# Layer 1 of image 1 by an adding DMA on the stored strip, a third tap product in the late slots, and two changes of order

### What does this kernel compute?

```python
# layer 0: x = x + conv_block(group_norm(x))
xh = conv1x1(gn(x), w_in, b_in)                 # 128 -> 256 channels
kernels = mlp(mean(xh))                         # a 3x3 kernel for each image and channel
y = depthwise_conv3x3(xh, kernels)
y = y * tanh(softplus(y))                       # Mish
x = x + conv1x1(y, w_out, b_out)                # 256 -> 128 channels
# layer 1: x = x + relu(real(ifft(mix(fft(gn(x))))))
#          fft, mix and ifft are over channels: one 128x128 matrix and a bias
x = x + relu(M @ gn(x) + b)
```

### What does the change do?

Strips of image 1 are stored to the output as soon as layer 0 has finished them, in slots 3 to 18. From slot 19 on ReLU overwrites the strip in X, and a DMA issued by GpSimd adds that strip to the stored one in the output; GpSimd's own additions are gone. The place in X is free once the adding DMA has landed. Slots 19 to 31 now have three tap products (ScalarE) and two sums (GpSimd) where they had two and one, and VectorE 6 taps where it had 7. In TensorE's queue layer 1's second product stands ahead of the side's products; in ScalarE's queue the Mish of the taps stands ahead of the two side evacuations, in all slots. Unused helpers and the renamed semaphore's declaration are left out of the diff here.

```diff
@@ -35,7 +35,7 @@
 
 
 def summed(n):
-    return 1 if n == 0 else 3 if STATS_END <= n < LAG1 else 2
+    return 1 if n == 0 else 3 if n >= STATS_END else 2
 
 
 def side_width(n):
@@ -330,7 +323,7 @@
                 b, s = n // STRIPS, n % STRIPS
                 if n >= X_SLOTS:
                     m = n - X_SLOTS
-                    eng.wait_ge(stored[m % 4], 16 * (m // 4 + 1))
+                    eng.wait_ge(z_added[m % 4], 16 * (m // 4 + 1))
                 else:
                     eng.wait_ge(w2_low_ready, 4)
                     if n >= X_SLOTS - 2:
@@ -351,7 +344,9 @@
 
             def store(m):
                 b, s = m // STRIPS, m % STRIPS
-                eng.wait_ge(added, 2 * m + 2)
+                eng.wait_ge(x1_ready, 2 * m + 2)
+                if m >= 4:
+                    eng.wait_ge(stored[m % 4], 16 * (m // 4))
                 eng.dma_start(out[b, :, s * SP:(s + 1) * SP], strip(m)).then_inc(stored[m % 4], 16)
 
             for n in range(STRIPS):
@@ -363,13 +358,11 @@
                 load_stat(c)
 
             for n in range(N):
-                if n >= LAG1 + 1:
-                    store(n - LAG1 - 1)
+                if 3 <= n < STRIPS + 3:
+                    store(n - 3)
                 if STRIPS <= n + 3 < N:
                     load_x(n + 3)
 
-            for m in range(N - LAG1 - 1, N - STRIPS):
-                store(m)
             for s in range(STRIPS):
                 m = N - STRIPS + s
                 for c0, c1 in final_parts(s):
@@ -552,9 +546,10 @@
                 if m % STRIPS + t == 0:
                     eng.wait_ge(layer1_bias_ready, i + 1)
                 eng.wait_ge(layer1_mm, 2 * m + t + 1)
-                if m >= 1:
-                    eng.wait_ge(added, 2 * m + t - 1)
-                act(relu_z(t), psL, ACT.Relu, bias=lb[:, i % 2:i % 2 + 1]).then_inc(relu_done, 1)
+                if t == 0:
+                    eng.wait_ge(stored[m % 4], 16 * (m // 4 + 1))
+                    eng.wait_ge(x1_squared, m + 1)
+                act(half(m, t), psL, ACT.Relu, bias=lb[:, i % 2:i % 2 + 1]).then_inc(relu_done, 1)
 
 
             eng.dma_start(wm[:, 1, 0, 0:4 * C], dft).then_inc(consts_in, 16)
@@ -675,10 +670,10 @@
                     evacuate(n + 2, 1)
                 if m == 0:
                     relu(m, 0)
+                mish_taps(n)
                 if n + 2 < N:
                     for t in range(2):
                         evacuate_side(n + 2, t)
-                mish_taps(n)
                 if n == 0:
                     for q in stats:
                         stats_x(q)
@@ -692,7 +687,9 @@
             def left_relu(q):
                 m, t = LEFT[q]
                 eng.wait_ge(layer1_mm, 2 * m + t + 1)
-                act(left_z(q), left_bank(q), ACT.Relu, bias=lb[:, 0:1]).then_inc(relu_done, 1)
+                if t == 0:
+                    eng.wait_ge(stored[m % 4], 16 * (m // 4 + 1))
+                act(half(m, t), left_bank(q), ACT.Relu, bias=lb[:, 0:1]).then_inc(relu_done, 1)
 
             def last_squares(t):
                 eng.wait_ge(last_ready, t + 1)
@@ -955,10 +952,12 @@
                     product_b(n + 2, 1)
                 if m == 0:
                     layer1(m, 0)
+                if m >= 1:
+                    layer1(m, 1)
                 if n + 2 < N:
                     for t in range(2):
                         product_side(n + 2, t)
-                if m >= 0:
+                if m == 0:
                     layer1(m, 1)
                 if n >= 1:
                     product_out(n - 1, 1)
@@ -1329,9 +1328,14 @@
                     P.tensor_tensor(products[0], products[0], products[k],
                                     ALU.add).then_inc(base_summed if last else part_summed, 1)
 
-            def add(m, t, z):
-                eng.wait_ge(relu_done, 2 * m + t + 1)
-                P.tensor_tensor(half(m, t), half(m, t), z, ALU.add).then_inc(added, 1)
+            def add_z(m):
+
+                b, s = m // STRIPS, m % STRIPS
+                eng.wait_ge(relu_done, 2 * m + 2)
+                if m >= 4:
+                    eng.wait_ge(z_added[m % 4], 16 * (m // 4))
+                eng.dma_start(out[b, :, s * SP:(s + 1) * SP], strip(m),
+                              accum_op=ALU.add).then_inc(z_added[m % 4], 16)
 
             eng.wait_ge(cleared, 9)
             eng.wait_ge(valid_in, 16)
@@ -1355,8 +1359,7 @@
                 if 2 <= n < N - 2:
                     cast(n + 2)
                 if m >= 1:
-                    for t in range(2):
-                        add(m - 1, t, relu_z(t))
+                    add_z(m - 1)
                 if 1 <= n < N - 3:
                     high(n + 3)
                 if s == 11 and build:
@@ -1384,13 +1387,10 @@
                 slot(n)
 
             residual(N - 2, 1)
-            for t in range(2):
-                add(N - LAG1 - 1, t, relu_z(t))
-            for q, (m, t) in enumerate(LEFT):
-                if q == 5:
+            for m in range(N - LAG1 - 1, N - STRIPS):
+                if m == N - STRIPS - 1:
                     root("1", B - 1)
-                    eng.wait_ge(layer1_folded, B)
-                add(m, t, left_z(q))
+                add_z(m)
 
 
 # ---- launch: each core has two images; the other inputs are repeated ----
```

More of the change, by code:

```diff
@@ L185, in conv_preact_kernel @@
         relu_done = sem("relu_done")
-        added = sem("added")
+        z_added = [sem(f"z_added{j}") for j in range(4)]
         bn_done = sem("bn_done")
@@ L292, in taps_f32 @@
             return (taps0 if i == 0 else (wtmp[:], zt[:, 0:3 * C], w1f[:, 0:3 * C]))[u]
-        def relu_z(t):
-            return (zt[:], w1f)[t]
         def xh_bank(n, u):
@@ L312, in left_bank @@
             return (psB[:, 0, :], psB[:, 1, :], psY[:, 0, :], psY[:, 1, :], psL, psB[:, 0, :])[q]
-        def left_z(q):
-            return zl[:, q, :]
         def final_pair(s):
@@ L379, in _ @@
                 eng.wait_ge(stored[j], 16 * (N // 4 + (j == (N - 1) % 4)))
+                eng.wait_ge(z_added[j], 16 * (N - STRIPS) // 4)
                 eng.wait_ge(x_in[j], 16 * (N - STRIPS) // 4)
```

### Where does the old version spend its time?

How to read it: one execution, slowest core, us unless ns; L and a number is a source line. 1 busy time by engine, 2 the same in 40 slices (tenths; PEclk the granted TensorE clock), 3 DMA queues, 4 the chain that set the end, 5 groups by cost and what they waited for, 6 DMA issues and landing times.

```text
span 546.6 us, 7132 instructions; the slowest of 8 cores (543.5 to 546.6 us)
## 1 busy us (share of the span) xinstructions
PE 471.2 (86%) x2289; PEld 238.2 (44%) x2289; DVE 490.9 (90%) x590; ACT 392.6 (72%) x713; POOL 334.3 (61%) x232
## 2 busy tenths in 40 slices
PE   1119889999999999999998999999999999989795
PEld 0016555655555543444433444444444444433342
DVE  2779789999999999999999999999999999997375
ACT  1315598888888988878888777777777777736464
POOL 0602247777777777788877557777776777546200
PEclk9999899999999999999999999999999999999799
DMA  7993033232325611111111113333333333011387
GB/s 209 329 335 139 1 97 97 59 97 60 96 59 149 198 20 20 21 20 19 19 22 21 19 20 81 87 90 93 94 92 91 92 95 95 38 40 66 126 299 278
DMA packets 16821, 53.06 MB, mean 97 GB/s; under 512 B 2064, under 2 KB 2064, under 8 KB 16784
## 3 DMA queue, kind: packets, MB, share of 16 engines
q1 hardware_dynamic: 12384, 44.96, 24.8%
q0 software_dynamic: 4032, 7.34, 9.3%
q10 hardware_dynamic: 368, 0.30, 0.2%
HBM read 43.16 MB, written 16.78 MB: 110 GB/s over the span
## 4 chain that ended last, share of the span: by engine, by line
DVE 39%; issue 22%; PE 18%; ACT 14%; DMA 4%; SPq 2%; POOL 0%; DVEq 0%; ACTq 0%; POOLq 0%
DVE psY L1086 24%; DVE psS L1101 11%; PE psA L802 4%; DMA X<-in_x_dram 4%; PE psOL L858 4%; ACT xh L458 3%; ACT wm L515 2%; SPq L358 2%; PE psY L1001 2%; PE psOL L1001 2%; PE psB L1001 2%; ACT wm L508 1%; ACT ob L539 1%; ACT junk L548 1%; DVE w2p L1142 1%
## 5 line engine op out<-in xcount | busy, mean ns | idle before, releaser
L1086 DVE SCALAR_TENSOR_TENSOR psY<-xh,vectors,psY 128x1024 f32<-128x1024 f32 x184 | 236.1, 1283 | 1.1
L1101 DVE SCALAR_TENSOR_TENSOR psS<-side,vectors,psS 128x512 f32<-128x512 f32 (+1 forms) x256 | 184.3, 720 | 2.7 <-ACT psS L495 0.2
L1308 POOL TENSOR_TENSOR X<-X,ob 128x512 f32<-128x512 f32 x62 | 82.0, 1323 | 119.6 <-ACT ob L539 119.5
L858 PE MATMUL psOL<-wm,packed 128*128 128x512 f32 x252 | 121.2, 604 | 3.1 <-issue 3.0
L1329 POOL TENSOR_TENSOR zl<-zl 128x1024 f32<-128x1024 f32 x40 | 94.8, 2369 | 6.0 <-ACT zl L484 4.1
L802 PE MATMUL psA<-hi,w2p 128*128 128x512 f16 (+5 forms) x324 | 94.1, 358 | 0.0
L802 PE MATMUL psA<-hi,wa 128*128 128x304 f16 (+9 forms) x312 | 86.0, 316 | 0.0
L484 ACT ACTIVATE zl<-xh,vectors 128x1024 f32<-128x1024 f32 x64 | 69.9, 1141 | 8.7 <-DVE psY L1086 8.1
L1303 POOL TENSOR_TENSOR lo<-X,hi 128x1024 f16<-128x1024 f32 x32 | 68.1, 2131 | 3.1 <-ACT hi L575 3.1
L858 PEld LDWEIGHTS psOL<-wm,packed 128*128 128x128 f32 x252 | 46.4, 191 | 46.7 <-issue 41.6
L539 ACT ACTIVATE ob<-psOL,vectors 128x512 f32<-128x512 f32 x62 | 42.7, 688 | 22.0 <-PE psOL L858 21.8
(11 more groups left out here) (212 smaller groups left out, 750.9 us busy)
## 6 DMA issues: line engine op xcount, KB each, us to landing
X<-in_x_dram SPq DMA_DIRECT2D x48, 512.0 KB, 5.6
out_dram<-X SPq DMA_DIRECT2D x31, 512.0 KB, 3.2
hi<-in_x_dram POOLq DMA_DIRECT2D x28, 256.0 KB, 4.5
X<-in_w_t_dram SPq DMA_DIRECT2D x2, 640.0 KB, 20.8
X<-in_w_t_dram SPq DMA_DIRECT2D x2, 512.0 KB, 19.3
packed<-in_weights_dram SPq DMA_DIRECT2D x1, 640.0 KB, 20.2
out_dram<-X SPq DMA_DIRECT2D x2, 256.0 KB, 3.4
wm<-in_dft_dram ACTq DMA_DIRECT2D x1, 256.0 KB, 6.1
```

What stands on the lines that cost most here:

```text
L858: last = mm(out_bank(n, t), woutt[:, h, :], wm[:, n % 2, h, t * TP:(t + 1) * TP], start=(h == 0), stop=(h == 1))
L1086: V.scalar_tensor_tensor(out=rows_of(tap_y), in0=xh[:, 8 * j + dy:8 * j + dy + 8, dx:dx + W], scalar=kk[i % 2][:, TAPS + k:TAPS + k + 1], ...
L1101: V.scalar_tensor_tensor(out=side_y(n), in0=side[:, 8 * j + dy:8 * j + dy + 8, dx:dx + side_width(n)], scalar=kk[i % 2][:, k:k + 1], in1=s ...
L1308: P.tensor_tensor(half(n, t), half(n, t), ob[:, t, :], ALU.add).then_inc(x1_ready, 1)
```

### How long did it take before?

| | us |
|---|---|
| median of 3 runs | 548.23 (547.42 to 549.0) |
| the profiled execution | 548.62 |
| span of its slowest core | 546.6 |
| spans of the 8 cores | 543.5 to 546.6 |

### Faster or slower?

The kernel now needs 3.2% less time.

The changed kernel takes 530.54 us (529.55 to 531.13), the kernel before 547.83 us in the same comparison; the ratio is 0.9682, 95% interval 0.9656 to 0.9708. That is 17.3 us faster, where 10 us were forecast; the range given began at 531.

A forecast was written before the change was run, and what follows sets the result against it. VectorE was taken to bound slots 19 to 31, with TensorE next once a tap is gone. 548.2 - 7.8 (late slots) - 2.5 (earlier Mish) = 537.9; forecast 538 us, range 531 to 549.

The forecast's parts named there:

- 13 late slots: Slots 19 to 31, layer 1 of image 1 beside layer 0 of image 2: 0.6 us saved in each, 7.8 us.
- the earlier Mish: Taps' Mish ahead of the side evacuations: up to 0.9 us of each of 12 waits could go; 2.5 us counted.
- the order of the limits: In slots 19 to 31 VectorE sets the 14.01 us slot, TensorE is close behind and sets it next.
- the last slot: Slot 31, counted among the 13 at 0.6 us each; the end phase was to keep its pace.
- TensorE's floor: Slots 19 to 31: 14.01 us less TensorE's visible 0.60 us wait, 13.4 us at best.
- The rival: Loop through the freed strip: if the adding DMA took 9 us, slots of 15.0 us, 558 us total; slower given 0.14.

### Why was the prediction wrong?

The forecast was 538 us, from 548.2 less 7.8 us for 13 late slots and 2.5 us for the earlier Mish; the kernel takes 530.5 us. The direction and the order of the limits held; the sizes of the terms were too small, 7 us in all: the Mish order by 2.9 us, the late slots by 2.5, the last slot by 1.6.

**The main cause.** The third tap product, with layer 1's product in TensorE's wait, took the 12 slots 19 to 30 from 14.01 us to 13.21 us on average (168.15 to 158.48 us in all), and 2.2 us more from the end; the earlier Mish took 5.4 us from slots 0 to 18. With the third product alone taken back the kernel took 543.32 us, and its late slots 14.01 us again: 9.7 + 2.2 = 11.9 of the 17.3 us hang on that tap. With the Mish order alone on the kernel before, it took 543.33 us, 5.5 us less than before.

**The late slots were said to be bound by VectorE, with TensorE next: right.** From 350 to 455 us (length, then busy time of PE, PEld, DVE, ACT and POOL) the kernel before and the changed one have:

```profile
350.00:455.00 105.00, 100.27 (x423) 45.40 (x422) 104.18 (x113) 80.78 (x145) 74.16 (x53) 1.00 0.39 101
```

```profile
350.00:455.00 105.00, 105.00 (x449) 48.45 (x447) 102.35 (x113) 91.60 (x158) 84.60 (x55) 1.00 0.52 93
```

VectorE was busy for 104.18 of 105 us before; in the changed kernel TensorE is busy for 105.00. The parts work only together: with the adding DMA and both orders but two products, the gain in these slots is zero; with three products and layer 1's product in its old place it is 3.2 us (538.08 us in all), nearly all of it in three slots at the two ends of the stretch; with both it is 9.7 us. The forecast left VectorE about 12.7 us, a whole tap of 1.28 us less. Where VectorE alone sets the slot, it takes 12.96 us, 1.05 less: instructions that follow each other overlap a little, and the side products close up behind the missing tap. That did not matter while TensorE set the slot above it.

**The step that gave TensorE's floor as 14.01 - 0.60 = 13.4 us: mis-sized.** The 0.60 us is the idle time in front of the waiting matmul in the kernel before. It is counted from the modelled end of the matmul ahead, and matmuls overlap. Here are the two matmuls ahead of the one that waited, and that one:

```profile
367.36 0.27 PE L848 MATMUL psB<-lo,wb 128*128 128x260 f16 x1
367.47 0.27 PE L849 MATMUL psB<-hi,wb 128*128 128x260 f16 x1
368.35 0.29 PE L847 MATMUL psB<-hi,wb 128*128 128x260 f16 x1 [0.60 <-ACT xh L458]
```

Undisturbed, such matmuls start every 0.11 us; here the next one starts 0.88 us later: 0.77 us were lost, not 0.60. So the floor is 14.01 - 0.77 = 13.24 us, and slots 20 to 29 of the changed kernel take 13.26 on average; slots 19 and 30 take the 12.96 us of VectorE. That is 9.7 us for 12 slots where the forecast had 7.8 for 13.

**The last slot was counted as one more late slot, 0.6 us: too small.** From the first tap of slot 31 to the end the time fell from 63.55 to 61.34 us; with the third product taken back it is 63.57 us. From that first tap to the end of VectorE's last side product it fell from 17.27 to 15.42 us. Of these 1.85 us, 1.05 are the missing tap and 0.8 the first tap itself. Before, it ran beside a GpSimd addition, which the forecast did not consider; in the changed kernel it does not:

```profile
482.89 1.27 POOL L1308 TENSOR_TENSOR X<-X,ob 128x512 f32<-128x512 f32 x1 [2.58 <-ACT ob L539]
483.18 2.07 DVE L1086 SCALAR_TENSOR_TENSOR psY<-xh,vectors,zl 128x1024 f32<-128x1024 f32 x1
```

```profile
466.08 1.29 DVE L1085 SCALAR_TENSOR_TENSOR psY<-xh,vectors,zl 128x1024 f32<-128x1024 f32 x1
```

The rest of the 2.2 us comes after VectorE's last addition, where the last stores end 0.7 us sooner; why is not shown. When GpSimd keeps layer 1's additions, VectorE's last side product again comes at 15.42 us, but the end gains only 1.0 of the 2.2 us.

**The earlier Mish was given 2.5 of the 11.0 us that VectorE had waited for it: too small, and the main miss.** The reason, that TensorE and ScalarE are loaded as well, is a guess against a row: the row said that VectorE stood still and for whom. The 11.0 us are those of the slowest core; the median core waited 9.5 us. Done alone, the reorder left 3.3 us of the waits, so 6.2 us went on the median core, and the kernel took 5.5 us less, about 0.25 us in each of slots 1 to 18 on average and 1.0 us in slot 0. It was also counted as nothing in the late slots since none of the waits lay there. That was true of the kernel before, and false once VectorE had lost a tap: with the Mish order undone in the changed kernel the total rose by 9.0 us to 540.36, 3.0 of them from slot 19 on. Of the 3.0 us, 1.2 are one wait of VectorE for the Mish in slot 20 and 0.9 the first tap of slot 31, lengthened beside a GpSimd addition; the ten slots between lost 0.7 us in all.

**The rival, a loop over cast, adding DMA, load and cast, did not close.** It needed the adding DMA to land within 7.4 us; it landed in 6.9 us at the median, at the upper end of the estimate of 5 to 7, and the load behind it in 3.4 us. In the stretch from 320 to 465 us the cast waited for its load once:

```profile
POOL lo L1302 <- DMA X<-in_x_dram: 0.3, 1, 0.3
```

The margin was real but thin.

**That GpSimd's additions had to go to a DMA was never priced.** The kernel with the third product and both orders, but with GpSimd adding, took 536.39 us, still 12.4 us faster than before. The adding DMA brought the last 3.4 to 5.3 us. By the traces GpSimd had room for the second sum beside its additions. But these stand ahead of layer 0's addition in its queue and push it into VectorE's first tap, which reads two operands from SBUF: that tap took 1.29 us at the median with the DMA and 1.75 us without it, and the slot 13.41 us, the 12.96 of VectorE and 0.45 more.

### What carries over to other kernels?

Where a row says that the binding engine stands still for another engine's work, and that work sits behind something nobody needs yet, credit most of the wait (in this kernel 6.2 us of waits removed gave 5.5 us), not a quarter. Take an engine's floor from starts to starts of its instructions, not from idle times behind modelled ends. When a change takes work from the binding engine, ask again of every wait and every overlap how it will look beside the lighter engine, and look at the first and last slots of a stretch by themselves: here they took 12.96 us where the ones between took 13.26, and the parts' gains did not add.

### What did the runs show of the hardware?

An adding DMA of 512 KB from SBUF onto HBM, issued by GpSimd, landed in 6.9 us at the median, a plain store of that size in 3.0 us; GpSimd spent 0.86 us on its issue. The converting load of 256 KB behind it in GpSimd's queue took 7.6 us at the median in the late slots, where it had taken 5.1 without the adding DMAs.

VectorE's tap with both tensors in SBUF and GpSimd's addition lengthen each other where they overlap, and the one that starts second is the longer. In one late slot with GpSimd adding, its addition ran from 387.74 to 389.00 us, and the tap that began at 388.36 took 1.73 us in place of 1.29; GpSimd's next addition began at 389.56, beside that tap, and took 1.66 us in place of 1.28. The taps with one tensor in PSUM stay at 1.28 us, 1.29 at the most, beside GpSimd's sums. The Trainium skill (SBUF — State Buffer, Who interferes with whom) says that a VectorE instruction with two SBUF inputs contends with a GpSimd instruction that reads SBUF, and that one with at most one SBUF input, outside the modes that use both ports, does not. The traces agree on both.
